# Forty-eight columns instead of thirty-two through each coupling and GRU product of a recurrent kernel

## The chip, the cores and the metric

The kernel runs on all 8 cores of one Trainium2 chip. Each core works on 8 of the 64 batch rows; the cores exchange nothing. The metric is the device time of the slowest core in microseconds; the time of a version is the median of several runs.

## The reference

Two recurrences run over the same 64 time steps. The first is a GRU cell on 512 features, whose state goes through a 512 x 1536 matrix in every step. The second is a fourth-order Runge-Kutta step (four stages) of an oscillator, whose coupling is a 512 x 512 matrix applied to the tanh of the state. Cut to what matters:

```python
# GRU, per step
gi = x @ W_ih + b_ih;  gh = h @ W_hh + b_hh
r = sigmoid(i_r + h_r);  z = sigmoid(i_z + h_z);  n = tanh(i_n + r * h_n)
h = (1 - z) * n + z * h
# oscillator, four times per step (RK4), drive = x + GRU output of the step
i_couple = tanh(q) @ coupling.T
dq = q - q**3 / 3 - p + drive + i_couple + bias
dp = EPSILON * (q + ALPHA - BETA * p)
```

The output is x plus the GRU's states plus the oscillator's q after each step, 64 x 64 x 512.

## The kernel before, in words

Features lie on partitions: 512 features are KC = 4 groups of 128, and a core's batch of B = 8 rows are the columns. So the state of a step is 128 x (4 x 8), and a full 512 x 512 product is 16 tiles of 128 x 128 weights, each with only 8 columns of real data.

The products are done in split precision. A moving value is a high part and a low part in f16, and so is every weight. A moving tile (`hmov` for the GRU, `mov[0]` and `mov[1]` in turn for the coupling) keeps a slot of SLOT = 56 columns for each of the 4 groups; the high part of the 8 columns lies at `HI`, the low part at `LO` right behind it, and everything else is zero, written once at the start. Each weight tile takes two products: the low weights with the high part alone (`WITH_LOW_WEIGHTS`: a run of columns that ends with the high part), and the high weights with both parts (`WITH_HIGH_WEIGHTS`). Before, either run has STREAM = 32 columns, of which 24 or 16 are zeros: the zeros stand ahead of the high part for the first run and behind the low part for the second. The results go to a slot of 56 columns in PSUM; VectorE reads only the 8 columns at `HI` and the 8 at `LO` there (`columns`).

TensorE's order is written out by hand. `stage(n)` is the coupling of one Runge-Kutta stage, 16 products with low weights and then 16 with high weights (line L289). Its low-weight products wait for `th_done` (the tanh written by ScalarE, L446), its high-weight products for `tl_done` (the low part written by VectorE, L707). `gru_sums` (L263 low weights, L265 high weights) does one gate with 32 products: `candidate_sums` and `reset_sums` share the bank `rn_b`, `update_sums` has `z_b`. Within a step the order is: stage 0, candidate, stage 1, reset, stage 2, update, stage 3. Nothing stands between stage 3 of one step and stage 0 of the next, except in the steps in which `late_input_row` (L231) computes one row of the input product of the later half of the sequence with 256 columns. A step so has 4 x 32 + 3 x 32 = 224 products of 32 columns, each with a weight load of its own.

The way from one stage to the next: VectorE adds the low columns (`add_low`, the tile `part`), then the high columns (`next_q`), in two halves of the features; ScalarE takes the tanh into `mov` and once more into `t32`; VectorE subtracts to get the low part. All VectorE work stands in one queue in an order written by hand, with the GRU's gates between the stages' sums. GpSimd does the small sums that nothing waits for at once.

At the start the weights arrive by DMA, ScalarE and VectorE split them, and TensorE computes the input product of the first half (256 columns, then 64 and 192) while they come. In the first steps VectorE, ScalarE and GpSimd do some remaining splitting beside the steps.

Of the kernel before, what the change touches and what calls it, by code (L numbers as in the profile page):

```python
# [49 lines left out]
def gru_fhn(nc, x, cond, w_ih, w_hh, vecs_in, coupling, out):  # L50
    _, NX, KC, CX = x.shape
    B = cond.shape[2]
# [27 lines left out]

    STREAM = 4 * B
    AT_HI = STREAM - B
    AT_LO = STREAM
    SLOT = AT_HI + STREAM
    HI, LO = slice(AT_HI, AT_HI + B), slice(AT_LO, AT_LO + B)
    WITH_LOW_WEIGHTS, WITH_HIGH_WEIGHTS = slice(0, STREAM), slice(AT_HI, SLOT)

    def term(s, i):  # L90

# [13 lines left out]
    with ctx:  # L105
        def sb(name, shape, dt=F32):
            return ctx.enter_context(nc.sbuf_tensor(name, shape, dt))
# [26 lines left out]
        h = sb("h", [P, KC, B])  # L134
        hmov = sb("hmov", [P, KC, SLOT], F16)
        hn_bias = sb("hn_bias", [P, KC, B])
# [7 lines left out]
        qraw = sb("qraw", [P, KC, B])  # L144
        mov = [sb("mov0", [P, KC, SLOT], F16), sb("mov1", [P, KC, SLOT], F16)]
        t32 = sb("t32", [P, KC, B])
# [78 lines left out]
        def _(pe):  # L225
# [32 lines left out]
            def gru_sums(bank, at, gate, first, tiles, done=None):  # L258

                for i, k in tiles:  # L260
                    m = gate * KC + i
                    slot = bank[:, (at + i) * SLOT:(at + i + 1) * SLOT]
                    nc.tensor.matmul(slot[:, WITH_LOW_WEIGHTS], whh[1][:, k, m * P:(m + 1) * P], hmov[:, k, WITH_LOW_WEIGHTS],  # L263
# [18 lines left out]
            def stage(n, turned=0):  # L282
# [3 lines left out]
                def product(wp, m, mh, k, cols, start=False):  # L286
                    i = m - HALVES[mh][0]
                    slot = banks[mh][:, i * SLOT:(i + 1) * SLOT]
                    return nc.tensor.matmul(slot[:, cols], wp[:, k, m * P:(m + 1) * P], t[:, k, cols],  # L289
# [335 lines left out]
        def _(dve):  # L625
# [7 lines left out]
            def columns(b, part, n=KC, first=0):  # L633

                return b[:, first * SLOT:(first + n) * SLOT].rearrange("p (k c) -> p k c", c=SLOT)[:, :, (HI, LO)[part]]

# [280 lines left out]
```

## Time and profile before

| | |
|---|---|
| median of 3 runs | 463.12 us (462.75 to 464.53) |
| profiled execution, its own time | 462.28 us |
| its span on the slowest core | 460.4 us |
| spans of the 8 cores | 457.9 to 460.4 us |
| TensorE busy | 409.7 us, 89% |
| VectorE busy | 430.3 us, 93% |
| ScalarE, GpSimd busy | 294.7 us, 221.5 us |
| mean granted clock of TensorE | 0.980 to 0.993 |

The span runs from the first to the last instruction of the slowest core; the execution's own time is 1.9 us longer. Busy time of an engine is the time in which at least one of its instructions is under way. On TensorE many products are under way at once, and their ends are modelled, so the time that one product costs is the distance between two starts, not its duration. The granted clock is a share of 2.4 GHz: 1.00, or 0.50 for 1.2 GHz.

### The profile page before, as it was taken

Reading aid. Unit: us, or ns where it says so; the run is one execution under the profiler, and the core shown is the slowest. Engines: PE = TensorE matmul, PEld = TensorE weight load, DVE = VectorE, ACT = ScalarE, POOL = GpSimd, SP = SyncE. Lnnn points to the kernel's source line nnn. Section 1 sums busy time; section 2 is a strip of 40 time slices with the busy share of each in tenths; the row PEclk is TensorE's granted clock in tenths of the full one; section 3 lists DMA queues with packets and bytes.
Section 4 is the critical chain, followed back from the end, with each engine's and each line's share of the span. In section 5 each row is a group of like instructions: output and inputs, shape, how many; then the busy total and the mean of one; then the engine's idle time right before and its main releaser. Section 6 shows DMA issues by size and latency. Waiting matters only on the chain.

```text
span 460.4 us, 37349 instructions; the slowest of 8 cores (457.9 to 460.4 us)
## 1 busy us (share of the span) xinstructions
PE 409.7 (89%) x14672; PEld 397.2 (86%) x14672; DVE 430.3 (93%) x3429; ACT 294.7 (64%) x2043; POOL 221.5 (48%) x914
## 2 busy tenths in 40 slices
PE   0797898999999999999999889988898889988894
PEld 0697888999999999999998888988898888988894
DVE  2868999999999999999999999999999999999996
ACT  3786656666666666666666666666666666666663
POOL 0004665554455445544554555554554555555552
PEclk9998799999999999999999999999999999999996
DMA  6980000000000000000000000000000000000000
GB/s 150 327 258 4 6 6 0 6 14 1 2 1 13 1 1 1 1 14 1 1 1 17 2 1 1 1 14 1 1 1 12 1 1 1 1 14 1 1 1 14
DMA packets 5839, 10.27 MB, mean 22 GB/s; under 512 B 896, under 2 KB 1920, under 8 KB 5760
## 3 DMA queue, kind: packets, MB, share of 16 engines
q1 hardware_dynamic: 5760, 9.47, 6.9%
q14 instruction: 60, 0.49, 0.3%
q8 instruction: 19, 0.31, 0.3%
HBM read 8.42 MB, written 1.05 MB: 21 GB/s over the span
## 4 chain that ended last, share of the span: by engine, by line
PE 79%; DVE 7%; ACT 4%; SPq 3%; issue 3%; DMA 3%; POOL 0%; POOLq 0%; DVEq 0%
PE cur L289 45%; PE rn_b L265 11%; PE rn_b L263 11%; PE z_b L265 6%; PE z_b L263 5%; SPq L215 3%; ACT mov L446 3%; PE x_b L231 3%; DMA whh_raw<-in_w_hh 3%; DVE part L627 2%; DVE q L627 2%; DVE lin L627 1%; DVE mov L707 1%; ACT gi L406 0%; DVE w L627 0%
## 5 line engine op out<-in xcount | busy, mean ns | idle before, releaser
L289 PE MATMUL cur<-mov,cpl_lo 128*128 128x32 f16 x4096 | 143.1, 177 | 31.9 <-ACT mov L446 30.5
L289 PEld LDWEIGHTS cur<-mov,cpl_lo 128*128 128x128 f16 x4096 | 122.4, 96 | 39.9 <-ACT mov L446 37.9
L289 PE MATMUL cur<-mov,cpl_hi 128*128 128x32 f16 x4096 | 146.5, 177 | 1.2 <-DVE mov L707 1.2
L289 PEld LDWEIGHTS cur<-mov,cpl_hi 128*128 128x128 f16 x4096 | 125.2, 96 | 2.0 <-DVE mov L707 1.7
L263 PE MATMUL rn_b<-hmov,whh_lo 128*128 128x32 f16 x2048 | 118.5, 177 | 0.0
L265 PE MATMUL rn_b<-hmov,whh_hi 128*128 128x32 f16 x2048 | 118.5, 176 | 0.0
L446 ACT ACTIVATE mov<-q 128x16 f16<-128x16 f32 x384 | 79.6, 207 | 52.2 <-DVE q L627 52.2
L263 PEld LDWEIGHTS rn_b<-hmov,whh_lo 128*128 128x128 f16 x2048 | 108.4, 96 | 0.0
L265 PEld LDWEIGHTS rn_b<-hmov,whh_hi 128*128 128x128 f16 x2048 | 108.2, 95 | 0.0
L707 DVE TENSOR_TENSOR mov<-t,mov 128x16 f16<-128x16 f32 x512 | 91.2, 178 | 5.7
L627 DVE SCALAR_TENSOR_TENSOR part<-cur,base 128x16 f32<-128x16 f32 x512 | 86.4, 174 | 4.0 <-PE cur L289 1.0
L531 POOL TENSOR_TENSOR zs<-zs,zterm 128x32 f32<-128x32 f32 x192 | 48.3, 252 | 65.1 <-ACT zterm L395 65.0
L447 ACT ACTIVATE t<-q 128x16 f32<-128x16 f32 x384 | 76.6, 199 | 0.0
L263 PE MATMUL z_b<-hmov,whh_lo 128*128 128x32 f16 x1024 | 59.6, 177 | 0.6 <-issue 0.6
L446 ACT ACTIVATE mov<-qraw 128x16 f16<-128x16 f32 x128 | 26.6, 208 | 51.7 <-DVE qraw L627 51.7
L265 PE MATMUL z_b<-hmov,whh_hi 128*128 128x32 f16 x1024 | 59.6, 177 | 0.0
L627 DVE SCALAR_TENSOR_TENSOR q<-cur,part 128x16 f32<-128x16 f32 x384 | 58.8, 169 | 0.0
L263 PEld LDWEIGHTS z_b<-hmov,whh_lo 128*128 128x128 f16 x1024 | 54.4, 96 | 0.7 <-issue 0.7
L265 PEld LDWEIGHTS z_b<-hmov,whh_hi 128*128 128x128 f16 x1024 | 54.3, 96 | 0.0
L531 POOL TENSOR_TENSOR lin<-lin,lin_term 128x32 f32<-128x32 f32 x192 | 47.9, 250 | 9.7 <-DVE hn L627 0.4
L627 DVE SCALAR_TENSOR_TENSOR v<-sq,q 128x32 f32<-128x32 f32 x256 | 51.3, 200 | 0.0
L721 DVE TENSOR_TENSOR sq<-q 128x32 f32<-128x32 f32 x256 | 50.8, 198 | 0.0
(80 smaller groups left out, 808.2 us busy)
## 6 DMA issues: line engine op xcount, KB each, us to landing
wih_raw<-in_w_ih SPq DMA_DIRECT2D x12, 256.0 KB, 8.5
whh_raw<-in_w_hh SPq DMA_DIRECT2D x12, 256.0 KB, 9.7
xr<-in_x SPq DMA_DIRECT2D x2, 512.0 KB, 9.8
cpl_raw<-in_coupling SPq DMA_DIRECT2D x4, 256.0 KB, 11.8
out<-y SPq DMA_DIRECT2D x8, 128.0 KB, 2.1
vecs<-in_vecs SPq DMA_DIRECT2D x1, 14.0 KB, 2.1
h<-in_cond SPq DMA_DIRECT2D x1, 16.0 KB, 6.9
```

What stands on the lines that cost most here:

```text
L215: sp.dma_start(to[:, k, gate_features(gate)], source[k * P:(k + 1) * P, gate_features(gate)]).then_inc(arrived[gate][k], 16)
L231: last = nc.tensor.matmul(out_cols, wp, xp, start=start and k == e == 0, stop=False, skip_group_check=True)
L263: nc.tensor.matmul(slot[:, WITH_LOW_WEIGHTS], whh[1][:, k, m * P:(m + 1) * P], hmov[:, k, WITH_LOW_WEIGHTS], start=first and i == k == 0, ...
L265: last = nc.tensor.matmul(slot[:, WITH_HIGH_WEIGHTS], whh[0][:, k, m * P:(m + 1) * P], hmov[:, k, WITH_HIGH_WEIGHTS], start=False, stop=Fa ...
L289: return nc.tensor.matmul(slot[:, cols], wp[:, k, m * P:(m + 1) * P], t[:, k, cols], start=start, stop=False, skip_group_check=True)
L446: nc.scalar.activation(mov[n % 2][:, k0:k1, HI], src[:, k0:k1, :], ACT.Tanh).then_inc(th_done, 1)
L447: nc.scalar.activation(t32[:, k0:k1, :], src[:, k0:k1, :], ACT.Tanh).then_inc(t32_done, 1)
L531: return nc.gpsimd.tensor_tensor(flat(o), flat(a), flat(b), op)
L627: return nc.vector.scalar_tensor_tensor(out=o, in0=a, scalar=k, in1=b, op0=op0, op1=op1)
L707: nc.vector.tensor_tensor(mov[n % 2][:, k0:k1, LO], t32[:, k0:k1, :], mov[n % 2][:, k0:k1, HI], ALU.subtract).then_inc(tl_done, 1)
L721: nc.vector.tensor_tensor(flat(sq), flat(q[s]), flat(q[s]), ALU.mult).then_inc(sq_done, 1)
```

## The change

The stream of every coupling and GRU product is 48 columns instead of 32. In the moving tiles and in the PSUM slots, all zeros now stand ahead of the data: the high part moves from column 24 to 40, the low part from 32 to 48, and the slot ends with the low part at column 56. A run with low weights covers columns 0 to 47, one with high weights columns 8 to 55. The slot keeps its 56 columns; the number of instructions, their order and their waits are the same. The products with the inputs (L231) are untouched.

```diff
-    STREAM = 4 * B
+
+    STREAM = 6 * B
     AT_HI = STREAM - B
     AT_LO = STREAM
-    SLOT = AT_HI + STREAM
-    HI, LO = slice(AT_HI, AT_HI + B), slice(AT_LO, AT_LO + B)
-    WITH_LOW_WEIGHTS, WITH_HIGH_WEIGHTS = slice(0, STREAM), slice(AT_HI, SLOT)
+    SLOT = AT_LO + B
+    HI, LO = slice(AT_HI, AT_LO), slice(AT_LO, SLOT)
+    WITH_LOW_WEIGHTS, WITH_HIGH_WEIGHTS = slice(0, STREAM), slice(SLOT - STREAM, SLOT)
```

## Rows read from the trace of the kernel before

**Rows 1.** The head of the page and its first part: busy us, share, instructions.

```profile
span 460.4 us, 37349 instructions; the slowest of 8 cores (457.9 to 460.4 us)
PE 409.7 (89%) x14672; PEld 397.2 (86%) x14672; DVE 430.3 (93%) x3429; ACT 294.7 (64%) x2043; POOL 221.5 (48%) x914
```

**Rows 2.** The page's chain that ended last, shares of the span by engine.

```profile
PE 79%; DVE 7%; ACT 4%; SPq 3%; issue 3%; DMA 3%; POOL 0%; POOLq 0%; DVEq 0%
```

**Rows 3.** The chain in order of time, around one gap: start us, us, what.

```profile
305.84 0.62 PE cur L289 x24
...
306.48 0.17 DVE part L627
...
306.97 0.22 ACT mov L446
...
307.24 0.78 PE cur L289 x20
```

**Rows 4.** Groups of instructions by form, TensorE: busy us, mean ns | idle before.

```profile
L289 PE MATMUL cur<-mov,cpl_hi 128*128 128x32 f16 x4096 | 146.5, 177 | 1.2 <-DVE mov L707 1.2
L289 PE MATMUL cur<-mov,cpl_lo 128*128 128x32 f16 x4096 | 143.1, 177 | 31.9 <-ACT mov L446 30.5 <-DVE cpl_lo L627 1.3
L263 PE MATMUL rn_b<-hmov,whh_lo 128*128 128x32 f16 x2048 | 118.5, 177 | 0.0
...
L263 PE MATMUL z_b<-hmov,whh_lo 128*128 128x32 f16 x1024 | 59.6, 177 | 0.6 <-issue 0.6
...
L231 PE MATMUL x_b<-xhi,wih_hi 128*128 128x256 f16 x64 | 18.5, 289 | 13.9 <-DVE wih_lo L627 13.9
...
L231 PE MATMUL cur<-xhi,wih_hi 128*128 128x64 f16 x16 | 1.5, 193 | 0.0
```

**Rows 5.** Timeline of TensorE, an update gate at full clock: start us, us, what.

```profile
200.74 0.18 PE L263 MATMUL z_b<-hmov,whh_lo 128*128 128x32 f16 x1
...
201.54 0.55 PE L289 MATMUL cur<-mov,cpl_lo 128*128 128x32 f16 x16
```

**Rows 6.** The same, 48 products of 64 columns and what follows.

```profile
28.31 0.19 PE L231 MATMUL cur<-xhi,wih_hi 128*128 128x64 f16 x1
...
29.71 0.18 PE L263 MATMUL z_b<-hmov,whh_lo 128*128 128x32 f16 x1
```

**Rows 7.** The same, a reset gate at half clock and what follows.

```profile
46.24 0.19 PE L263 MATMUL rn_b<-hmov,whh_lo 128*128 128x32 f16 x1
...
47.09 0.59 PE L289 MATMUL cur<-mov,cpl_lo 128*128 128x32 f16 x16
```

**Rows 8.** Windows: busy us of each engine, granted clock (1.00), DMA share, GB/s.

```profile
20.00:30.00 10.00, 10.00 (x187) 9.29 (x185) 7.63 (x13) 8.64 (x17) 0.00 (x0) 1.00 1.01 331
30.00:40.00 10.00, 7.79 (x182) 7.34 (x179) 6.71 (x34) 7.16 (x33) 3.21 (x11) 0.96 0.22 68
40.00:50.00 10.00, 8.96 (x316) 8.49 (x312) 9.48 (x73) 5.98 (x41) 5.91 (x22) 0.70 0.01 3
50.00:60.00 10.00, 8.64 (x304) 8.28 (x304) 9.84 (x74) 6.50 (x48) 6.72 (x23) 0.83 0.02 7
...
300.00:310.00 10.00, 8.80 (x333) 8.56 (x330) 9.73 (x82) 6.59 (x48) 4.74 (x20) 1.00 0.05 16
...
450.00:460.00 10.00, 4.92 (x156) 4.39 (x152) 6.75 (x52) 3.55 (x28) 3.05 (x13) 0.61 0.05 15
```

**Rows 9.** Timeline of TensorE, stages of the last step; in brackets idle before.

```profile
449.73 0.58 PE L289 MATMUL cur<-mov,cpl_lo 128*128 128x32 f16 x16 [0.60 <-ACT mov L446]
...
451.36 0.58 PE L289 MATMUL cur<-mov,cpl_lo 128*128 128x32 f16 x16 [0.60 <-ACT mov L446]
...
453.01 0.61 PE L289 MATMUL cur<-mov,cpl_lo 128*128 128x32 f16 x16 [0.60 <-ACT mov L446]
```

**Rows 10.** Cores: span and mean granted clock, lowest and highest.

```profile
core 0: 460.4 us, clock 0.980
...
core 4: 459.7 us, clock 0.993
```

## The prediction

> **What bounds the kernel now.** Start at the head of the page [rows 1]: TensorE is busy 89% of the span and VectorE 93%, so neither share settles who sets the end. The shares of the chain that ended last do [rows 2]: 79% of it is TensorE and 7% VectorE. VectorE works all the time but rarely is what the end waits for. The chain in order of time shows how the engines alternate within one step [rows 3]. TensorE's products follow each other without a break until the fourth stage of a step is through at 306.46 us. There the next stage needs the result: the part sum starts at 306.48, the tanh that writes the moving operand at 306.97, and the next coupling product at 307.24. In that gap TensorE has nothing to do, since no GRU product stands between stage 4t+3 and stage 4t+4 in its program. Stages 0, 1 and 2 are each followed by 32 GRU products, about 0.8 us, and the groups of instructions show no wait there: the idle time of the coupling products is 31.9 us, 30.5 of it after the tanh at L446 [rows 4].
>
> So a step (6.5 us in the middle of the run) is 224 products, one after the other, and one gap of about 0.6 us. The price of this change is decided by the distance between the starts of two products. It does not stand in the mean durations (177 ns is how long one product is under way, and many are under way at once); it is read from starting times.
>
> **The pitch of 32 columns, and of others.** At full clock the update gate's 32 products start at 200.74 and the next coupling product at 201.54 [rows 5]: 0.80 us for 32, 25.0 ns each, though 32 columns at 2.4 GHz take only 13.3 ns. Of each 25 ns the array streams for about half. At 64 columns, 48 products start from 28.31, and what follows them at 29.71 [rows 6]: 29.2 ns each, which is 64/2.4 = 26.7 plus 2.5. Every one of these has its own weight load too. So the load is not added to the stream: an added load of 25 − 13.3 = 11.7 ns would give 38 ns at 64 columns. In a stretch granted half the clock, 32 products of 32 columns start from 46.24 and the next at 47.09 [rows 7]: 26.6 ns, which is 32/1.2 with nothing added. That fixes the shape: the pitch is the longer of a floor near 25 ns that doesn't double when the clock halves, and the time of the stream.
>
> **The terms.** There are 8192 coupling products and 6144 GRU products of this kind (the L265 groups repeat the counts of L263, 2048 and 1024), 14336 in all [rows 4].
>
> 1. Sixteen more columns at full clock. The stream is 48/2.4 = 20.0 ns, with the 2.5 of the 64-column rows 22.5 ns. That is under 25.0, so the pitch stays and 14336 × 0 = 0 us. What hides the 6.7 ns is the floor itself; the cover is 2.5 ns thick and ends at about (25 − 2.5) × 2.4 = 54 columns. From above the nearest row is 64 columns: a straight line between 25.0 at 32 and 29.2 at 64 gives 27.1 at 48, or 14336 × 2.1 = 30 us. From below a gain is excluded: nothing is taken from the stream and no product less is issued. I take 0, since the half-clock row shows two limits that do not blend: a stream only 1.7 ns above the floor came out at the stream's own time.
>
> The Trainium skill, "TensorE: Matmul & The Clock Gate", section "Back-to-back issue gap", puts one price, about 60 cycles or 25 ns, on all widths from 1 to 64. By that rule this term is 0 as well; at 64 columns it disagrees with the trace, which has 29.2 ns, and the measurement decides where the floor ends.
>
> 2. The last product of a stage ends later. The durations grow from 177 to 193 ns over 32 columns [rows 4], 0.5 ns a column, so 16 columns are 7 to 8 ns until VectorE may read. Behind stages 0, 1 and 2 this is hidden by the 32 GRU products; were it not, it would be three times as much again. Behind stage 4t+3 it lengthens the gap: 63 × 7 ns = 0.45 us. The high and low parts lie in other columns, but a product releases nobody before its whole stream is through, so their place is worth nothing.
>
> 3. The stretches at half clock. There the floor no longer covers anything: 48 columns take 48/1.2 = 40 ns in place of 26.6. The windows of 30 to 60 us show a granted clock of 0.96, 0.70 and 0.83, and the last one 0.61, where one in the middle has 1.00 [rows 8]. With levels of 1 and 0.5, the time at half clock is twice what is missing: 0.8 + 6.0 + 3.4 = 10.2 us early, in three stretches, and 7.8 us at the end. Before the early falls TensorE stood idle in parts of the stretch (VectorE and GpSimd are then splitting late inputs and a step takes longer), yet not every core falls: core 4 averages 0.993 [rows 10], which is 6.4 us at half clock, no more than its tail. I take it that these three disappear, because the same products then keep the array streaming for 20 of 25 ns rather than 13.3. The gain is small: 10.2 us at 26.6 instead of 25.0 ns are 10.2 × 0.06 = 0.6 us, part of it behind VectorE; I take −0.3. If they stay, the 10.2 us hold 255 products instead of 383, and 128 × 25 ns = 3.2 us are lost.
> In the tail five stages follow each other with gaps and no GRU product between: they start at 449.73, 451.36 and 453.01, each after 0.60 us of idle time [rows 9], and two more follow. With 7.8 us at half clock before 460, the clock falls after the second. The change does not fill the gaps, so I take it to fall again. The next stage waits for 24 or 32 products of the one before, each 13.4 ns later: 0.32 to 0.43 us for each of the three stages after the fall, +1.2 us. If the clock holds there, this is 0.
>
> 4. What costs nothing. A PSUM slot is 56 columns before and after, as are the moving tiles; the memsets, the strides, the number of instructions and their waits stay. The high part moves from column 24 to 40, the low part from 32 to 48; each ScalarE and VectorE instruction still touches 8 columns a slot. No transfer changes.
>
> Sum, against the profiled execution: 460.4 + 0 + 0.45 − 0.3 + 1.2 = 461.7 us of span. Its own time is 462.28, 1.9 us above the span, so about 463.6. The median of the runs, 463.12, lies 0.84 above the profiled execution. With half of that as the profiled run's luck I forecast 464.2 us, +0.2%.
>
> **The rivals.** That the change does nothing at all is excluded as a case of its own: 16 more columns are streamed, and only their cost is open.
>
> A. The floor does not cover 48 columns, and TensorE pays for each. It is decided in one place, the start-to-start time of products at full clock: above 25.16 ns the change costs over 2.3 us. At the straight line's 27.1 ns it is 30 us: 494 us. For it speaks that no row has a width between 32 and 64, and that the margin is 2.5 ns. Against it, that the 32-column row is flat at 25.0, that 64 columns sit exactly on stream plus 2.5, and that the half-clock row shows no blend. At the worst all 6.7 ns of the longer stream are paid, because the load never runs beside it: 14336 × 6.7 = 96 us, 560 in all; against that stands the 38 ns that it would make of 64 columns, where 29.2 is measured. The Trainium skill's same section gives 81 ns for sustained pairs of load and product at 128 columns and 56 for the product alone, which speaks for this worst case. Chance 0.10, of which 0.01 is the worst case.
>
> B. The columns do not count for the clock, or not enough: the early stretches stay at half clock and now hurt. Then 3.2 instead of −0.3, so 464.2 + 3.5 = 467.7 us, +1.0%. For it: the gaps that precede them stay as long. Against it: a busier array in the same time. Chance 0.12.
>
> C. The clock falls where it held. More columns a second on all eight cores at once could bring the granted clock down in the middle. At half clock a microsecond holds 25 products of 48 columns where it held 40, so 0.375 us is lost in each; a tenth of the 410 us of steps at half clock would be 15 us, 479 us in all. Against it speaks that the 256-column products of the beginning stream without a pause at granted 1.00, in the window from 20 to 30 us [rows 8], with real data in every column, while the columns that are added here are zeros, and that the cores average 0.980 to 0.993 [rows 10]. The Trainium skill, on the same page under "Seeing it yourself", has a peak-current limit that takes a die to 13/16 of its clock once three of its cores run dense products; by that figure a 48-column stream would be 24.6 ns, some 27 with the 2.5, about 30 us in sum. No stretch of this trace shows such a level. Chance 0.04, half of it for that limit.
>
> D. The clock holds everywhere, in the tail too: 464.2 − 1.2 = 463.0 us, no change. Chance 0.24. The forecast itself, with the early stretches gone and the tail as it is, has 0.50.
>
> **How the numbers follow.** Two medians of this kernel closer than about 0.5% (2.3 us) can't be told apart. The forecast and D lie within it: 0.70 of their 0.74, with 0.03 faster, where the executions of before had more half-clock stretches than the profiled one, and 0.01 slower. A, C and most of B are slower: 0.25; the rest of B within, as not every core has three stretches. So faster 0.03, same 0.72, slower 0.25. The range takes in D, B and a pitch up to 25.3 (+4.3 us) and a spread of 0.3%: 461.5 to 468.5. A at full size and C stay outside, 0.14 and a remainder.
>
> **What would show it.** In the profile of the changed kernel: 32 products of a gate at full clock in 0.80 us (term 1; 0.86 would be rival A); durations of 184 or 185 ns (term 2); the gap before stage 4t+4 unchanged at 0.60; the windows from 30 to 60 us at 1.00 (term 3; 0.70 and 0.83 again is rival B); the tail's stages 1.95 to 2.06 us apart instead of the 1.63 of [rows 9] if the clock falls there. A granted clock below 0.95 in a middle slice would be rival C. I would be most wrong if the pitch moved by even 1 ns, which is 14 us.

## The result, and the profile after

The changed kernel takes 464.24 us (median of 22 runs, 463.51 to 466.08) against 463.06 us before (22 runs, 462.11 to 465.28). The ratio is 1.0024, with a 95% interval of 1.0015 to 1.0033: slower by about a quarter of a percent, which counts as no change by the bound of 0.5%. The forecast was 464.2 us. The number came out; the terms behind it did not all come out. They erred in opposite directions and cancelled, which was luck.

The head of the page, its first part and the engine shares of the chain, which answer to [rows 1, 2]:

```profile
span 462.7 us, 37349 instructions; the slowest of 8 cores (459.5 to 462.7 us)
...
PE 411.6 (89%) x14672; PEld 398.7 (86%) x14672; DVE 430.9 (93%) x3429; ACT 295.1 (64%) x2043; POOL 222.8 (48%) x914
...
PE 79%; DVE 7%; ACT 4%; SPq 3%; issue 3%; DMA 3%; POOL 0%; POOLq 0%; DVEq 0%
```

Nothing in the picture has moved: the shares are those of before, and as many instructions are issued. The groups of instructions by form, TensorE (busy us, mean ns | idle before), against [rows 4]:

```profile
L290 PE MATMUL cur<-mov,cpl_hi 128*128 128x48 f16 x4096 | 148.5, 183 | 1.2 <-DVE mov L708 1.2
L290 PE MATMUL cur<-mov,cpl_lo 128*128 128x48 f16 x4096 | 144.7, 183 | 32.0 <-ACT mov L447 30.3 <-DVE cpl_lo L628 1.7
```

The durations are 183 ns instead of 177, the idle time is the same. The starting times of an update gate's 32 products at full clock (start us, us), against [rows 5]:

```profile
307.06 0.18 PE L264 MATMUL z_b<-hmov,whh_lo 128*128 128x48 f16 x1
...
307.86 0.31 PE L290 MATMUL cur<-mov,cpl_lo 128*128 128x48 f16 x6
```

0.80 us for 32 products, 25.0 ns each, as with 32 columns. The windows of the slowest core (busy us of each engine, granted clock third from the end), against [rows 8]:

```profile
30.00:40.00 10.00, 7.08 (x136) 6.51 (x132) 6.72 (x31) 7.56 (x33) 2.65 (x8) 0.96 0.33 96
40.00:50.00 10.00, 9.17 (x305) 8.80 (x303) 8.01 (x62) 5.21 (x37) 5.30 (x19) 0.87 0.01 3
50.00:60.00 10.00, 8.57 (x316) 8.18 (x313) 9.90 (x79) 6.68 (x47) 6.45 (x25) 1.00 0.02 5
...
450.00:460.00 10.00, 6.67 (x224) 6.03 (x220) 8.91 (x73) 5.27 (x40) 4.17 (x17) 1.00 0.01 2
```

Two things differ here. Of the three early stretches at half clock on the slowest core one is left (0.8 + 2.6 = 3.4 us), and the tail now keeps the full clock. The cores, against [rows 10]:

```profile
core 5: 459.5 us, clock 1.000
core 6: 462.7 us, clock 0.996
```

Five of the eight cores have that one early stretch (0.995 to 0.996), three have none (0.999 to 1.000). Before, too, five cores had an early stretch and three had none; what has gone are the second and third ones that followed on two of these cores, and single ones near 255 us on two cores. Ahead of the first coupling stage TensorE is idle for 1.5 to 1.7 us on the five cores that fall after the change, and for 0.8 to 1.0 us on the three that do not. In the 22 runs 62 of 176 cores have a mean clock of at most 0.996, as a core with one stretch has in the profile (two more, at 0.93, are another matter); they end at 461.75 us in the mean, the others at 460.6, and in 17 runs the slowest core is one of them. The stretch is dear now. In it 16 coupling products take 0.64 us, 40 ns each (start us, us), against [rows 7]:

```profile
41.42 0.81 PE L290 MATMUL cur<-mov,cpl_lo 128*128 128x48 f16 x16
42.06 0.73 PE L290 MATMUL cur<-mov,cpl_hi 128*128 128x48 f16 x16
```

And the stages of the tail, against [rows 9], stay 1.60 us apart where they had been 1.63 to 1.65:

```profile
455.47 0.58 PE L290 MATMUL cur<-mov,cpl_lo 128*128 128x48 f16 x16 [0.60 <-ACT mov L447]
...
457.06 0.58 PE L290 MATMUL cur<-mov,cpl_lo 128*128 128x48 f16 x16 [0.59 <-ACT mov L447]
...
458.66 0.58 PE L290 MATMUL cur<-mov,cpl_lo 128*128 128x48 f16 x16 [0.60 <-ACT mov L447]
```

The second stage of a step and the third, at full clock (start us, us):

```profile
305.02 0.59 PE L290 MATMUL cur<-mov,cpl_hi 128*128 128x48 f16 x16
305.45 0.18 PE L264 MATMUL rn_b<-hmov,whh_lo 128*128 128x48 f16 x1
...
306.66 0.56 PE L290 MATMUL cur<-mov,cpl_hi 128*128 128x48 f16 x16
307.06 0.18 PE L264 MATMUL z_b<-hmov,whh_lo 128*128 128x48 f16 x1
```

The same 16 products take 0.43 us in the second stage and 0.40 in the third.

**Where the time went.** From the timelines of all eight cores I took the starting times of each block of products in the steps between 262 and 440 us (some 210 steps for each kernel) and averaged. A block lasts from its first start to the next block's.

| | before | after | |
|---|---|---|---|
| step period, us | 6.4761 | 6.4902 | +14.1 ns, × 63 = +0.89 us |
| high-weight block of the second stage | 0.4281 | 0.4324 | +4.3 ns |
| fourth stage's high-weight block and the gap | 1.1542 | 1.1593 | +5.1 ns |
| a GRU block of 32 products | 0.8001 | 0.8023 | +2.2 ns, three times |
| first coupling product to the first of the fourth step's last stage, no early stretch | 27.28 us | 27.31 us | |
| the same with one stretch | 27.5 to 27.65 us | 28.4 to 28.6 us | a stretch costs 1.1 to 1.3 us; before 0.2 to 0.35, and 0.6 on the core with three |

Such means of single blocks scatter by some 2 ns from profile to profile, periods by up to 5.

### The profile page after: what moved, and what is told of

Same layout as the page of the kernel before. It is cut to its first block, busy times and chain, and to the rows that moved or that the text cites. A ratio compares the mean times of both kernels' runs of the same rounds, so it can differ in the third digit from the quotient of the medians.

```text
span 462.7 us, 37349 instructions; the slowest of 8 cores (459.5 to 462.7 us)
## 1 busy us (share of the span) xinstructions
PE 411.6 (89%) x14672; PEld 398.7 (86%) x14672; DVE 430.9 (93%) x3429; ACT 295.1 (64%) x2043; POOL 222.8 (48%) x914
## 4 chain that ended last, share of the span: by engine, by line
PE 79%; DVE 7%; ACT 4%; SPq 3%; issue 3%; DMA 3%; POOL 0%; POOLq 0%; DVEq 0%
PE cur L290 44%; PE rn_b L264 11%; PE rn_b L266 11%; PE z_b L264 5%; PE z_b L266 5%; SPq L216 3%; ACT mov L447 3%; DMA whh_raw<-in_w_hh 3%; PE x_b L232 3%; DVE part L628 2%; DVE q L628 2%; DVE lin L628 1%; DVE mov L708 1%; ACT gi L407 0%; DVE w L628 0%
## 5 line engine op out<-in xcount | busy, mean ns | idle before, releaser
L290 PE MATMUL cur<-mov,cpl_lo 128*128 128x48 f16 x4096 | 144.7, 183 | 32.0 <-ACT mov L447 30.3
L290 PE MATMUL cur<-mov,cpl_hi 128*128 128x48 f16 x4096 | 148.5, 183 | 1.2 <-DVE mov L708 1.2
L264 PE MATMUL rn_b<-hmov,whh_lo 128*128 128x48 f16 x2048 | 120.3, 183 | 0.0
L266 PE MATMUL rn_b<-hmov,whh_hi 128*128 128x48 f16 x2048 | 120.2, 183 | 0.0
L266 PEld LDWEIGHTS rn_b<-hmov,whh_hi 128*128 128x128 f16 x2048 | 109.3, 96 | 0.0
L264 PE MATMUL z_b<-hmov,whh_lo 128*128 128x48 f16 x1024 | 60.3, 183 | 1.0 <-DVE whh_lo L628 0.8
L266 PE MATMUL z_b<-hmov,whh_hi 128*128 128x48 f16 x1024 | 60.2, 183 | 0.0
L447 ACT ACTIVATE mov<-qraw 128x16 f16<-128x16 f32 x128 | 26.6, 208 | 51.8 <-DVE qraw L628 51.8
```

The costliest lines, as they stand in the source:

```text
L266: last = nc.tensor.matmul(slot[:, WITH_HIGH_WEIGHTS], whh[0][:, k, m * P:(m + 1) * P], hmov[:, k, WITH_HIGH_WEIGHTS], start=False, stop=Fa ...
L447: nc.scalar.activation(mov[n % 2][:, k0:k1, HI], src[:, k0:k1, :], ACT.Tanh).then_inc(th_done, 1)
```

## The experiments

All variants are written with four widths in place of one; the slot ends with the high and the low part as in the changed kernel:

```diff
+    AT_HI, AT_LO = SLOT - 2 * B, SLOT - B
+    def runs(low, high):
+        return slice(AT_LO - low, AT_LO), slice(SLOT - high, SLOT)
+    GRU_LOW, GRU_HIGH = runs(gl, gh)
+    CPL_LOW, CPL_HIGH = runs(cl, ch)
```

`gru_sums` uses the first pair, `stage` the second. The runs of before that each group of variants is compared with were made on the same chip.

**e1. Only the layout**, widths 32, 32, 32, 32, slot 56.

> The streams stay at 32 columns, but the slot is laid out as in the changed kernel: all zeros ahead, the high part at column 40, the low part at 48. Theory W (the width of the stream costs, the place of the data nothing): no difference to the kernel before, ratio 1.000 within 0.001, step period 6.476 us, half-clock stretches at the start and in the tail as before. Rival L (the place of the parts costs ScalarE and VectorE time or delays the reading): the period grows towards the 6.490 us of the changed kernel.

463.60 us against 463.24, ratio 1.0011 (0.9998 to 1.0023). The period was 6.4809 us; the tail fell to half clock on all cores. The second stage's block was at 0.4245 us, not longer, but the GRU blocks were at 0.801 to 0.803 although they stream 32 columns. So the 2.2 ns seen in these blocks after the change is no effect of their width. Whether the layout costs the 5 ns a step that the period shows (0.3 us) or this is scatter, this run does not settle.

**e2. Only the GRU products wide** (48, 48, 32, 32).

> Only the GRU products stream 48 columns, the coupling products 32; layout with zeros ahead. Of the 14.1 ns by which the step period grew (6.4761 to 6.4902 us), theory W gives about 6.7 ns to the three GRU blocks (0.8001 to 0.8023 us each) and about 7 to 8 ns to the coupling products' later end. So here the period should be 6.483 us: 0.44 us over 63 steps. Rival (all of it is the later end of a stage that VectorE waits for): 6.476 us here, all of it in the coupling variant. Clock: array busier than before, so the tail at full clock and at most one early stretch, which costs less than the 1.25 us of the changed kernel as only GRU products are long.

463.57 us, ratio 1.0007 (0.9997 to 1.0018). The period was 6.4780 us, 2 ns above before: what I had put down to the GRU products, 6.7 ns, is not there, and the rival holds. Three cores had an early stretch, which cost them 1.0 us. The tail fell to half clock on all cores: window 450 to 460 us of the slowest core, granted 0.74:

```profile
450.00:460.00 10.00, 5.82 (x186) 5.20 (x182) 8.25 (x66) 4.48 (x35) 3.69 (x15) 0.74 0.01 2
```

**e3. Only the coupling products wide** (32, 32, 48, 48).

> Only the coupling products stream 48 columns, the GRU products 32; layout with zeros ahead. Theory W: period 6.483 to 6.484 us, with 5 ns in the gap after the fourth stage and 4 ns in the second stage's high-weight block (0.4281 to 0.4324 us before and after the change), the GRU blocks back at 0.8001 us. Rival (only the later end): 6.490 us. The tail has no GRU products, so if it holds the full clock here and not in the GRU variant, the columns streamed in the tail itself decide its clock.

464.24 us, ratio 1.0022 (1.0009 to 1.0034), as the whole change. The period was 6.4924 us, the second stage's block 0.4345, the last block with the gap 1.1586. Three cores had an early stretch, at 0.6 to 0.8 us. The same window now has the full clock:

```profile
450.00:460.00 10.00, 5.43 (x174) 4.79 (x170) 7.94 (x63) 4.33 (x33) 3.49 (x15) 1.00 0.01 2
```

All of the change's cost per step sits in the coupling products, and so does the clock of the tail.

**e4. All 56 columns wide** (slot 64).

> All products stream 56 columns, slots of 64. Theory M (the pitch is the longer of a floor of 25.0 ns and columns/2.4 + 2.5 ns): 25.8 ns, 14336 x 0.8 = 12 us, 475 us, and a gate's 32 products take 0.83 us. Rival S (the floor reaches further, to 64 columns at least, as one price for narrow products): no more than 465 us. Rival I (a straight line between 32 and 64 columns, which the 48-column result already speaks against): 28.1 ns, +44 us.

472.36 us, ratio 1.0194 (1.0178 to 1.0211). An update gate, start us:

```profile
305.03 0.19 PE L267 MATMUL z_b<-hmov,whh_lo 128*128 128x56 f16 x1
...
305.86 0.57 PE L293 MATMUL cur<-mov,cpl_lo 128*128 128x56 f16 x16
```

0.83 us for 32, and the mean over all steps is 0.8267, 25.83 ns each: 56/2.4 + 2.5 to the hundredth. The floor ends between 48 and 56 columns, as theory M has it; rivals S and I fall. The whole cost 9 us and not 12: the period grew by 134 ns instead of 224 × 0.83 = 186. The rest came out of waits that the first two stages had before: the second stage's high-weight block shrank to 0.4132 us, which is 16 products at the new pitch without a wait. The Trainium skill, "TensorE: Matmul & The Clock Gate", section "Back-to-back issue gap", has one price of about 25 ns for 1 to 64 columns; 25.8 ns at 56 and 29.2 at 64 disagree, and the measurement decides.

**e5. The changed kernel with the idle time ahead of the first stage filled.**

```diff
+            pe.wait_ge(gi_done, 4)
+            for n in range(12):
+                nc.tensor.matmul(cur[0][0][:, 0:CX], wih[0][:, n % KC, 0:P], xhi[:, 0, n % KC, :],
+                                 start=True, stop=False, skip_group_check=True)
             pe.wait_ge(cpl_lo_done, KC)
```

> The changed kernel with 12 products of 256 columns put ahead of the first coupling stage, where TensorE sits idle for 0.8 to 1.7 us until VectorE has split the coupling's weights; their sums go to a bank that the first stage clears, so they compute nothing that is used. Theory I (the idle time there lets the clock fall some 2 us later, and at 48 columns that stretch costs 1.25 us from the first coupling product to the last): no core has a half-clock stretch between 30 and 60 us, coupling from first to last 419.8 us on all cores, median about 0.8 us below the changed kernel's 464.24, so 463.4. Rival (the fall has another cause): stretches on about half the cores as before and 464.2 or, where the filling delays the first stage by up to 0.5 us, more.

463.71 us, ratio to before 1.0013 (1.0000 to 1.0027); the changed kernel had 1.0024. No core fell between 30 and 60 us:

```profile
30.00:40.00 10.00, 9.01 (x190) 8.38 (x187) 6.71 (x33) 7.71 (x34) 2.74 (x9) 1.00 0.33 98
40.00:50.00 10.00, 9.17 (x339) 8.71 (x334) 9.23 (x72) 5.93 (x42) 6.34 (x24) 1.00 0.01 3
```

From the first to the last coupling stage it was 419.7 to 420.5 us on all cores, where the changed kernel had 419.6 to 419.9 without and 420.7 to 421.4 with a stretch. Theory I holds for the mechanism. The 12 runs agree: a mean clock of 0.995 or 0.996 on 2 of 96 cores (four more, at 0.93, aside), against 62 of 176 at most at 0.996 in the changed kernel, and these two cores, at 463.6 us, are the slowest of their runs. Of the expected 0.8 us the median shows 0.5, and the two intervals overlap, so the gain in time itself is likely rather than shown.

**e6. Coupling products with high weights at 16 columns**, the rest 48 (48, 48, 48, 16).

> As the changed kernel, but the coupling's products with high weights stream only their 16 columns of data; the low-weight ones and the GRU products keep 48. Theory E (only the end of the coupling's last products counts, twice in a step: behind the fourth stage and, hidden among the products, in the second): against the changed kernel's 6.490 us the period falls by 2 x 32/2.4 = 27 ns to 6.463, against the kernel before by 13 ns, 0.8 us: 462.3. Rival (it is the number of columns of all coupling products): about 6.480. Rival (the clock suffers): a granted clock under 1.00 between 60 and 445 us. In the tail the clock falls again, as its coupling products stream 32 columns in the mean.

The period was 6.4632 us: 27.0 ns under the changed kernel, which is what theory E gives, and well beyond the scatter of up to 5 ns. Both places show it, the second stage's block at 0.4203 us and the last with the gap at 1.1447. The clock was 1.00 between 60 and 445 us. But the time was 463.68, ratio 1.0010 (0.9997 to 1.0023), not 462.3. The tail fell, and there 48-column products with low weights cost 40 ns each. Stages of the tail, start us:

```profile
453.36 0.82 PE L293 MATMUL cur<-mov,cpl_lo 128*128 128x48 f16 x16 [0.60 <-ACT mov L450]
...
455.19 0.82 PE L293 MATMUL cur<-mov,cpl_lo 128*128 128x48 f16 x16 [0.60 <-ACT mov L450]
...
457.02 0.82 PE L293 MATMUL cur<-mov,cpl_lo 128*128 128x48 f16 x16 [0.60 <-ACT mov L450]
```

1.83 us apart instead of 1.60, and two cores, the slowest among them, had an early stretch as well, at 1.1 us. In the profiled execution the stages take 418.2 to 419.0 us without a stretch, about 1.0 us less than after the change, and 419.9 and 420.1 on the two that had one.

**e7. No zeros streamed** (8, 16, 8, 16).

> No zeros streamed at all: 8 columns with low weights, 16 with high weights, in all coupling and GRU products. Theory P (the added zeros are what holds the clock): half clock through most of the steps, TensorE's pitch nevertheless 25 ns, as 16/1.2 = 13.3 ns are below the floor; the 144 input products of 256 columns among the steps take 213 ns instead of 107, +15 us at the most, and the coupling's last product ends later than at full clock: 470 to 480 us. Rival N (the clock does not depend on the streamed columns): clock as before, and a period of 6.463 us or less: 462 us.

491.67 us, ratio 1.0613 (1.0595 to 1.0631). Theory P holds for the clock, 0.50 on all cores through the steps:

```profile
40.00:50.00 10.00, 9.18 (x329) 8.95 (x327) 9.20 (x69) 5.80 (x40) 6.10 (x23) 0.50 0.01 3
...
300.00:310.00 10.00, 8.80 (x323) 8.62 (x321) 9.62 (x81) 6.13 (x46) 5.20 (x22) 0.50 0.00 1
```

It fails for the price. A gate's 32 products, start us:

```profile
303.92 0.17 PE L267 MATMUL rn_b<-hmov,whh_lo 128*128 128x8 f16 x1
...
304.77 0.57 PE L293 MATMUL cur<-mov,cpl_lo 128*128 128x8 f16 x16
```

0.85 us, 26.7 ns each, though the streams are 8 and 16 columns, 6.7 and 13.3 ns at half clock. So half clock has a floor of its own at 26.7 ns. A step in the middle took 6.772 us, 0.296 us more than before, of the 224 × 1.7 = 0.37 us that the longer pitch alone would give, as waits took up the rest; over 63 steps that is 18.6 us. The twelve steps with the 256-column input products took 7.89 us instead of 6.62, some 12 us beyond that in all. The 26.6 ns that the prediction read as "32/1.2 with nothing added" [rows 7] are at this floor too: 32 columns last exactly as long at half clock, so that row could not tell the two apart.

**e8. e6 and e5 together.**

> The two edits of the runs before together: high-weight coupling products of 16 columns, the rest 48, and 12 filling products ahead of the first stage. If both theories hold, no early half-clock stretch and a period of 6.463 us: 461.5 to 462 us, under both kernels. If only the period holds: 462.3.

462.99 us against 463.39, ratio 0.9994 (0.9981 to 1.0007), above the 461.5 to 462 that was expected. Period 6.4639 us, no early stretch on any core, the tail's stages 1.83 us apart. Under the changed kernel, not distinguishable from the kernel before.

**e9. As e8 with low-weight coupling products of 32 columns** (48, 48, 32, 16).

> GRU products 48 columns, coupling products 32 with low and 16 with high weights, 12 filling products ahead of the first stage. Theory E and the half-clock price: period 6.463 us as with 48 low-weight columns, no early stretch, the tail at half clock but its stages 1.62 us apart instead of the 1.83 that 48-column low-weight products cost there (16 x 13.3 ns = 0.21). So 0.6 us under the 462.99 of the same with 48: 462.4, ratio to the kernel before 0.998. Rival: fewer columns bring the early stretches back or the clock under 1.00 in the middle: 463 or more.

463.50 us against 463.94, ratio 0.9991 (0.9980 to 1.0002). Period 6.4602 us, the tail's stages 1.62 apart: both as expected, and yet only 0.4 us and not 0.9 under before. Stretches at half clock were back, though not right behind the first stage: at 53, 59 and 68 us on three cores, of which the two earlier ones cost about 1 us each, and near 254 us on two more. The chip of e9 and e10 differs as well: on it most cores run part of the time at a clock between the two levels (last section), with either kernel. It is the lowest ratio of the study, but its interval reaches over 1.

**e10. As e8, and the five stages that come last with 48 columns for both weights.**

```diff
-            def stage(n, turned=0):
+            def stage(n, turned=0, high=CPL_HIGH):
...
-                stage(n, 1)
+                stage(n, 1, slice(SLOT - 48, SLOT))
```

> As the fastest so far (GRU 48, coupling 48 with low and 16 with high weights, filling products), but the five stages that come last stream 48 columns with both weights. Theory T (what the tail streams itself decides its clock): the clock holds in the tail, its stages 1.60 us apart instead of 1.83, period 6.463 us: 0.6 to 0.7 us under 462.99, so 462.3. Rival (what the steps ahead of it streamed counts too): the tail falls nevertheless and costs more, 463.3.

464.09 us against 463.94, ratio 1.0003 (0.9992 to 1.0015): neither theory. The tail fell on four cores and held on four in the profile. Stages of a core that fell, then of one that held:

```profile
453.14 0.82 PE L293 MATMUL cur<-mov,cpl_lo 128*128 128x48 f16 x16 [0.60 <-ACT mov L453]
...
455.20 0.82 PE L293 MATMUL cur<-mov,cpl_lo 128*128 128x48 f16 x16 [0.60 <-ACT mov L453]
```

```profile
452.71 0.58 PE L293 MATMUL cur<-mov,cpl_lo 128*128 128x48 f16 x16 [0.60 <-ACT mov L453]
...
454.31 0.58 PE L293 MATMUL cur<-mov,cpl_lo 128*128 128x48 f16 x16 [0.60 <-ACT mov L453]
```

2.06 us apart against 1.60. What the steps ahead of the tail stream, or where a core's steps lie in time, must count too, since the tail's own products are those of the changed kernel, where it held on all eight.

## Why the prediction was right, and where it was not

**Term 1, the pitch: right in result.** 48 columns start 25.0 ns apart, and e4 shows the same form at 56. One leg of the argument was wrong, though. "The half-clock row shows two limits that do not blend" took 26.6 ns for the stream's time; e7 shows that half clock has a floor of the same size, for 8 and 16 columns alike. That row said nothing about blending. The 64-column row alone carried the form, and e4 confirms it. Rival A's worst case, loads added to the stream, would have shown 31.7 ns at 48 columns.

**Term 2, the later end: right behind the fourth stage, and put at nothing behind the first, where it counts as well.** "Behind stages 0, 1 and 2 this is hidden by the 32 GRU products" fails for the first of them. The second stage's high-weight products wait for the low part of the tanh, which hangs on the first stage's end. The wait is about 26 ns (0.4281 us for 16 products that take 0.4023 elsewhere) and does not show as idle time, because the products before it are still under way. It sits at the block's fifth product, the first to need the second half of the low part, and at the sixth: in the mean these start 36.8 and 38.8 ns after the one before them, after the change 41.6 and 38.8, in e6 28.9 and 38.9, all others about 25. A later end therefore counts twice in a step: 2 × 6.7 = 13.3 ns, measured 14.1, and 0.89 us in place of 0.45. e3 (all of it in the coupling), e2 (nothing in the GRU) and e6 (−27.0 ns for 32 columns less, twice 13.3) show it from three sides. So do all profiles at full clock together, e4 with its longer pitch aside: with 16 columns in the high-weight coupling products the period is 6.460 to 6.464 us (e6, e8, e9, e10), with 32 it is 6.476 to 6.481 (before, e1, e2), with 48 it is 6.490 to 6.493 (after, e3, e5), 16 and 13 ns from mean to mean. Against e1 and e2 alone, which have the layout of after, the change's growth is 9 and 12 ns; its size is known to some 5 ns, which at 63 steps is 0.3 us.

**Term 3, the early stretches: sign wrong.** "I take it that these three disappear" held for those after the first. The first stayed on five of eight cores, as many as before the change, and at 40 ns a product it costs 1.2 us within the first four steps, as the prediction had priced a stretch (3.2 us for three). So the slowest core, which is mostly one with a stretch, paid about +0.7 to +1.0 us more than before, where −0.3 was forecast. e5 shows that the idle time before the first coupling stage brings it about: filled, no core of the profile falls there. It is not all, though: the three cores that hold after the change have the shorter idle time, 0.8 to 1.0 us, but in the profiles of before, e2, e3 and e6 some cores hold after 1.7 us of it. Which of them fall stays open. Rival B was right for the first stretch and wrong for the two after it.

**Term 3, the tail: wrong.** "The change does not fill the gaps, so I take it to fall again" was 1.2 us that did not come; the tail held on all cores and became 0.03 us a stage shorter. Its price was right: where 48 columns met half clock in e10, the stages were 2.06 us apart, the upper end of the 1.95 to 2.06 that the prediction gives. e2 and e3 show that the coupling products' width decides between these two runs; in e6 and e8, with half of these products narrow again, it falls, and e10 shows that the tail's own width is not all. What else counts stays open.

**The sum.** In place of 0 + 0.45 − 0.3 + 1.2 = 1.35 us the profile has 0 + 0.89 + (0.7 to 1.0) − 0.1 = 1.5 to 1.8 for a core with an early stretch and 0.8 for one without; the medians differ by 1.18. The forecast met it because an error of −1.3 us in the tail and errors of +1.0 to +1.3 in the early stretch and +0.4 in term 2 all but cancelled. Its last step also has a slip: 463.6 plus half of 0.84 is 464.0, not 464.2. Of the rivals, A is refuted for 48 columns, and C does not show in the profile, though in one of the 22 runs two cores averaged 0.93; what happened is D in the tail together with one third of B.

## What to carry to other kernels

Where each narrow product brings its own weights, the distance between starts is the longer of a floor and the stream, so here zeros up to 48 columns are free at full clock, but at half clock only up to 32, and not in the last product that another engine waits for: make that one as narrow as its data. That is worth 13 to 16 ns of a 6.5 us step for 16 columns, and no kernel here turned it into a time clearly under that of before; in e6, e8 and e9 the tail's clock fell again. Zeros that hold the clock are worth their place: without any the kernel takes 6% longer. What they cost is to be sought in the few microseconds where the clock falls anyway. A wait shorter than a product's own duration never shows as idle time; compare the length of equal blocks within a step to find it.

## What the runs showed of the hardware that was not expected

The floor depends on the clock a little: 25.0 ns at full clock for 32 and 48 columns, 26.7 ns at half clock for 8 and 16. The latter is 32 cycles of 1.2 GHz; the former is more than 32 cycles of 2.4 GHz, which would be 13.3 ns. What sets either floor no run shows.

In e9 two cores of one die were granted 0.81 for some 160 us, from 22 to 183 us, a level between the two:

```profile
60.00:80.00 20.00, 17.97 (x682) 17.52 (x678) 19.66 (x161) 12.54 (x95) 11.49 (x45) 0.81 0.01 4
...
220.00:240.00 20.00, 19.64 (x710) 19.17 (x707) 19.31 (x163) 13.02 (x96) 10.35 (x44) 1.00 0.01 2
```

Their GRU blocks of 48 columns took 0.80 to 0.81 us there, 25.1 to 25.2 ns a product, against the 27 that the prediction had worked out for such a level: 48/(2.4 × 0.81) = 24.6 ns is still under the floor, and nothing like the 2.5 ns of the full clock is added. Wider products pay in full: 33 ns instead of 29 at 64 columns, 98 instead of 82 at 192, 131 instead of 109 at 256. So the level is not free. These two cores needed 162.1 and 161.8 us for their first 24 steps, where the three cores at full clock without an early stretch needed 160.2 to 160.8; that they ended at 459.7 and 460.1 us, among the other six (456.9 to 461.3), is because five of the six had a stretch at half clock instead.

Nor is it rare on that chip. Of the 23 runs of the kernel before that e9 and e10 are compared with, each has cores with a mean clock under 0.95, 126 of 184 cores in all, and they end 1.5 us later than the others of their run. It is 54 of 96 cores in e9, again 1.5 us later, and 60 of 96 in e10, 1.9 us. In the runs of e1 to e4 and of the kernel before beside them, on another chip, no core has so low a mean. As both sides of the ratios of e9 and e10 have it, they stand, but the few tenths of a microsecond that these two were to show lie well within what it costs.
